# Windowed attention on one TensorE: scores in quarter tiles, the last feed-forward tiles joined, and alternate steps in reverse order

**Profile.** How to read it: one execution, slowest core, us unless ns; L and a number is a source line. 1 busy time by engine, 2 the same in 40 slices (tenths; PEclk the granted TensorE clock), 3 DMA queues, 4 the chain that set the end, 5 groups by cost and what they waited for, 6 DMA issues and landing times. The chain is left out here.

```text
span 1936.2 us, 32989 instructions
## 1 busy us (share of the span) xinstructions
PE 1756.5 (91%) x10180; PEld 925.7 (48%) x10296; DVE 1245.7 (64%) x2763; ACT 1101.5 (57%) x2406; POOL 595.2 (31%) x807
## 2 busy tenths in 40 slices
PE   3579999769999999999999999999999999767996
PEld 3444444334545445454454545545455454423665
DVE  8654544265765857658576585765857657427986
ACT  4733434346665666656665566655666556426773
POOL 1536757321423314133151331413324132220000
PEclk9889999879999999999999999999999999879998
DMA  3643131332120211202122231120211201043110
GB/s 104 184 126 99 49 99 45 95 66 45 22 65 4 61 43 22 63 2 65 42 57 55 68 66 38 27 52 13 65 33 33 44 21 44 1 104 63 44 44 33
DMA packets 74619, 106.74 MB, mean 55 GB/s; under 512 B 8512, under 2 KB 50240, under 8 KB 74304
## 3 DMA queue, kind: packets, MB, share of 16 engines
q1 hardware_dynamic: 72384, 101.82, 20.6%
q0 software_dynamic: 2176, 4.19, 1.4%
HBM read 57.53 MB, written 14.90 MB: 37 GB/s over the span
## 5 line engine op out<-in xcount | busy, mean ns | idle before, releaser
L1864 ACT ACTIVATE norm_work<-masked,neg_top 128x256 f32<-128x256 f32 x512 | 254.5, 499 | 151.5 <-DVE neg_top L1684 82.4
L1964 POOL TENSOR_SCALAR norm_work<-norm_work,inv_sums 128x256 f32<-128x256 f32 x512 | 248.0, 497 | 277.4 <-DVE inv_sums L1692 277.4
L1973 POOL TENSOR_TENSOR wide<-hidden,wide 128x512 bf16<-128x512 f32 x96 | 126.1, 1320 | 581.9 <-ACT wide L1902 581.9
L1684 DVE CUSTOM_DVE_ANT_0 masked<-banks,mask 128x256 f32<-128x256 f32 x496 | 187.7, 418 | 55.9 <-PE banks L1401 54.9
L95 PE MATMUL banks<-oT,layer_parts 128*128 128x512 bf16 (+1 forms) x495 | 189.4, 383 | 5.7 <-DVE oT L1744 4.6
L96 PE MATMUL banks<-oT,layer_parts 128*128 128x512 bf16 (+1 forms) x497 | 189.4, 381 | 2.5 <-DVE oT L1703 1.7
L97 PE MATMUL banks<-oT,layer_parts 128*128 128x512 bf16 (+1 forms) x497 | 189.4, 381 | 0.8
L1418 PE MATMUL banks<-ident,norm_work 128*128 128x128 f32 x1024 | 155.5, 284 | 24.9 <-ACT wide L1871 14.5
L1401 PE MATMUL banks<-kT,q_hat 64*128 64x256 f32 x1024 | 147.5, 408 | 6.2 <-DVE kT L1636 6.2
L1418 PEld LDWEIGHTS banks<-ident,norm_work 128*128 128x128 f32 x1024 | 110.3, 142 | 81.8 <-POOL norm_work L1964 44.6
L1434 PE MATMUL banks<-wide,V 128*64 128x128 f32 x2048 | 143.8, 280 | 0.0
(11 more groups left out here) (321 smaller groups left out, 3596.3 us busy)
## 6 DMA issues: line engine op xcount, KB each, us to landing
halves_swapped<-raw SPq DMA_DIRECT2D x256, 128.0 KB, 2.3
rope<-in_rope SPq DMA_DIRECT2D x64, 256.0 KB, 5.0
late<-in_weights SPq DMA_DIRECT2D x16, 523.0 KB, 5.1
next_layer<-late SPq DMA_DIRECT2D x16, 261.5 KB, 3.7
tk_x<-in_x SPq DMA_DIRECT2D x8, 512.0 KB, 4.1
layer_parts<-lags SPq DMA_DIRECT2D x8, 512.0 KB, 7.8
gate_branch<-ACC SPq DMA_DIRECT2D x8, 512.0 KB, 3.2
x_rows<-in_x SPq DMA_DIRECT2D x8, 512.0 KB, 4.6
```

The lines of the kernel that those rows point to most:

```text
L1684: v.tensor_tensor_reduce(masked(u, e), ps[:, bank, at:at + 2 * WINDOW], mask_first[:, :] if first and w == 0 else mask[:, :], 1.0, -MASKED ...
L1864: f(probs[:, u % (DEEP + 1), e, :], masked(u, e), ACT.Exp, scale=-1.0, bias=neg_top[:, u % DEEP, e:e + 1], accum_out=sums[:, w, h:h + 1]). ...
L1964: g.tensor_scalar(probs[:, u % (DEEP + 1), e, :], probs[:, u % (DEEP + 1), e, :], inv_sums[:, w, 2 * p + e:2 * p + e + 1], 1.0, ALU.mult, ...
L1973: g.tensor_tensor(hh[0:rows, LO, j, :], hidden[0:rows, j % 2, :], hh[0:rows, HI, j, :], ALU.subtract)\
```

**Starting point.**

- time, median of 3: 1940.13 us (1938.51 to 1940.45)
- the profiled execution's own time, and its span: 1938.04 us, 1936.2 us
- TensorE busy: 1756.5 us (91%)
- VectorE, ScalarE, GpSimd busy: 1245.7, 1101.5, 595.2 us
- mean granted TensorE clock: 0.968

**Computes.**

```python
def local_attention(q, k, v):                 # per window of 128 queries: 256 keys
    ...
    bk, bv = (look_around(bk), look_around(bv))          # the window before, and its own
    sim = jnp.einsum('bhwid,bhwjd->bhwij', bq, bk)
    mask = (i < j) | (i > j + WINDOW) | (j == -1)        # i query, j key (absolute)
    sim = jnp.where(mask, -jnp.finfo(sim.dtype).max, sim)
    attn = jax.nn.softmax(sim, axis=-1)
    return jnp.einsum('bhwij,bhwjd->bhwid', attn, bv)

def _layer(x, wqkv, qs, ksc, wo, lg, lb, w1, b1, w2, b2):
    ...
    x = x + o @ wo
    h = shift_token(x)
    h = (h - mu) / jnp.sqrt(var + 1e-05) * lg + lb
    h = h @ w1 + b1                                      # 256 -> 2 * 682
    a, g = jnp.split(h, 2, axis=-1)
    return x + (a * jax.nn.gelu(g, approximate=False)) @ w2 + b2
```

**Change tried.** Scores: each product of 128 queries by 256 keys (64 rows of one head) becomes two, of 64 queries by 192 keys each. They write to the lower and the upper half of the partitions, and with the two heads of a pair there are four in four quarters of the array; the score columns outside are not written. The order on TensorE: steps with odd d run values, turned probabilities, scores; steps with even d stay scores, turned probabilities, values. The feed-forward: the last 42 rows of both branches (gate in rows 64 to 105, the other in rows 0 to 41) come from one product with zero padded weights instead of two, and in the second matrix the high and the low part of the last hidden tile lie side by side in one operand of 106 rows, so that four products with the last tile serve instead of six. VectorE makes the last low part in place of GpSimd; extra loads and zero fills set up the operands.

```diff
--- before.py
+++ after.py
@@ -38,9 +38,12 @@
 INNER = HEADS * HEAD
 WINDOW = 128
 QK_SCALE = 8.0
+HALF = WINDOW // 2
+SEEN = WINDOW + HALF
 FF = 682
 FFT = -(-FF // P)
-FF_LAST = FF - (FFT - 1) * P
+FF_FULL = (FFT - 1) * P
+FF_LAST = FF - FF_FULL
 
 GATE_WEIGHTS = KT * HID + HID + HIDT * DIM
 PIECES = 2 * CHUNKS
...
@@ -1160,6 +1165,11 @@
         ge = sb("ge", [P, 2, CHUNK])
         raw2 = sb("raw2", [P, 2 * PAIRS, CHUNK])
         hidden = sb("hidden", [P, 2, CHUNK])
+
+        hh_last = sb("hh_last", [P, CHUNK], BF16)
+        w2_last = sb("w2_last", [P, 2, DIM], BF16)
+        last_cols = sb("last_cols", [P, FFT + 1])
+        w1_last = sb("w1_last", [P, 2, KT, P], BF16)
         with_cos = sb("with_cos", [P, TILE_SLOTS, CHUNK])
         rk = sb("rk", [P, 2, CHUNK])
         spread = sb("spread", [P, P])
...
@@ -1225,12 +1234,14 @@
         scaled = signal("scaled", KT)
         normed_hi = signal("normed_hi", KT)
         normed_ready = signal("normed_ready", KT)
-        a_done = signal("a_done", FFT)
-        g_done = signal("g_done", FFT)
+        a_done = signal("a_done", FFT - 1)
+        g_done = signal("g_done", FFT - 1)
+        both_done = signal("both_done", 1)
         ge_ready = signal("ge_ready", FFT)
         hidden_ready = signal("hidden_ready", FFT)
         hh_hi = signal("hh_hi", FFT)
-        hh_lo = signal("hh_lo", FFT)
+        hh_lo = signal("hh_lo", FFT - 1)
+        last_lo = signal("last_lo", 1)
         w2_done = signal("w2_done", KT)
         x_out = signal("x_out", KT, credit=KT)
 
...
@@ -1279,6 +1290,18 @@
 
             def load_parts(first, end, signal_sem):
                 load(parts[:, :, first:end], m["next_layer"][:, :, first:end], signal_sem)
+
+            def load_last(layer, weights):
+
+                for kt in range(KT):
+                    for half in range(2):
+                        at = to_w1 + (2 * kt + half) * FF + FF_FULL
+                        load(w1_last[:, :, kt, half * HEAD:half * HEAD + FF_LAST], weights[:, :, at:at + FF_LAST], ffn_in.sem)
+                to = slice(to_w2 + (FFT - 1) * DIM, to_w2 + FFT * DIM)
+                for rows in (slice(0, FF_LAST), slice(HEAD, LAST_ROWS)):
+                    load(w2_last[rows, :, :], weights[0:FF_LAST, :, to], ffn_in.sem)
+                load(last_cols[HEAD:LAST_ROWS, :], a["layer_cols"][layer, 0:FF_LAST, 11:18],
+                     ffn_in.sem)
 
             def load_rope(turn, chunk):
                 for r in range(4):
...
@@ -1394,12 +1420,17 @@
 
                 if d >= EARLY // 2:
                     now(pe, s_masked, n, 4 * (d - EARLY // 2) + 4)
+                pe.sem_inc(m["pe_turn"], 1)
                 for i in range(2):
                     w, p = divmod(2 * d + i, PAIRS)
                     for e in range(2):
                         rows = slice(e * HEAD, (e + 1) * HEAD)
-                        last = mm(ps[:, score_bank(d, e), i * 2 * WINDOW:(i + 1) * 2 * WINDOW], q_hat[rows, p, w * P:(w + 1) * P],
-                                  kT[rows, p, w * P:w * P + 2 * WINDOW], start=True, stop=True)
+                        for half in range(2):
+                            queries = slice(half * HALF, (half + 1) * HALF)
+                            keys = slice(half * HALF, half * HALF + SEEN)
+                            last = mm(ps[queries, score_bank(d, e), i * 2 * WINDOW + keys.start:i * 2 * WINDOW + keys.stop],
+                                      q_hat[rows, p, w * P + queries.start:w * P + queries.stop],
+                                      kT[rows, p, w * P + keys.start:w * P + keys.stop], start=True, stop=True)
                 last.then_inc(s_done.sem, 1)
 
             def first_scores(n, d):
...
@@ -1444,10 +1475,16 @@
 
                 turn_probs(0)
                 for d in range(EARLY // 2, UNITS // 2 + 2):
-                    if d < UNITS // 2:
-                        scores(n, d)
-                    both(turn_probs, 2 * d - 3)
-                    both(weigh_values, 2 * d - 5)
+                    if d % 2 == 0:
+                        if d < UNITS // 2:
+                            scores(n, d)
+                        both(turn_probs, 2 * d - 3)
+                        both(weigh_values, 2 * d - 5)
+                    else:
+                        both(weigh_values, 2 * d - 5)
+                        both(turn_probs, 2 * d - 3)
+                        if d < UNITS // 2:
+                            scores(n, d)
                     if next_made is not None and d >= UNITS // 2:
                         now(pe, s_masked, n)
                         values(next_made, d - UNITS // 2)
...
@@ -1474,10 +1511,16 @@
                 mm(ps[:, 1, :], mean_of[:, :], squares[:, 1, :], start=False, stop=True).then_inc(var_done.sem, 1)
 
             def feed_forward(n, layer, next_made):
+
+                def up_product(bank, weights):
+                    for kt in range(KT):
+                        last = product_of_parts(nc, ps[:, bank, :], lambda r: weights(r, kt), lambda r: normed[:, r, kt, :],
+                                                start=(kt == 0), stop=(kt == KT - 1))
+                    return last
+
                 now(pe, normed_ready, n)
                 pe.wait_ge(ffn_in.sem, layer)
-                for j in range(FFT):
-                    rows = P if j < FFT - 1 else FF_LAST
+                for j in range(FFT - 1):
                     if j >= 2:
                         now(pe, ge_ready, n, j - 1)
                     elif next_made is not None:
...
@@ -1494,34 +1537,36 @@
                             now(pe, raw2_ready, next_made, 7 + j)
                         if j >= 2 and bank >= 4:
                             now(pe, hidden_ready, n, j - 1)
-                        for kt in range(KT):
-                            at = first + j * P
-                            last = product_of_parts(nc, ps[0:rows, bank, :], lambda r: w1[:, r, kt, at:at + rows],
-                                                    lambda r: normed[:, r, kt, :], start=(kt == 0), stop=(kt == KT - 1))
-                        last.then_inc(done.sem, 1)
+                        at = first + j * P
+                        up_product(bank, lambda r, kt: w1[:, r, kt, at:at + P]).then_inc(done.sem, 1)
                     if j == 1 and next_made is not None:
                         spread_norms(next_made, 1)
+                now(pe, hidden_ready, n, FFT - 2)
+                up_product(LAST_BANK, lambda r, kt: w1_last[:, r, kt, :]).then_inc(both_done.sem, 1)
                 if next_made is not None:
                     now(pe, unit_ready, next_made, 3)
 
-                for j in range(FFT):
-                    rows = P if j < FFT - 1 else FF_LAST
+                for j in range(FFT - 1):
                     if j == 2 and next_made is not None:
-                        now(pe, ge_ready, n)
+                        now(pe, ge_ready, n, FFT - 1)
                         first_scores(next_made, 0)
                     if j == 4 and next_made is not None:
                         first_scores(next_made, 1)
                     now(pe, hh_hi, n, j + 1)
                     for ot in range(KT):
                         for r in (HI, LO):
-                            mm(ps[:, 6 + ot, :], w2[0:rows, r, j, ot * P:(ot + 1) * P], hh[0:rows, HI, j, :],
+                            mm(ps[:, 6 + ot, :], w2[:, r, j, ot * P:(ot + 1) * P], hh[:, HI, j, :],
                                start=(j == 0 and r == HI), stop=False)
                 for ot in range(KT):
-                    for j in range(FFT):
-                        rows = P if j < FFT - 1 else FF_LAST
+                    for j in range(FFT - 1):
                         now(pe, hh_lo, n, j + 1)
-                        last = mm(ps[:, 6 + ot, :], w2[0:rows, HI, j, ot * P:(ot + 1) * P], hh[0:rows, LO, j, :],
-                                  start=False, stop=(j == FFT - 1))
+                        mm(ps[:, 6 + ot, :], w2[:, HI, j, ot * P:(ot + 1) * P], hh[:, LO, j, :], start=False, stop=False)
+
+                    now(pe, hh_hi, n)
+                    now(pe, last_lo, n)
+                    for r in (HI, LO):
+                        last = mm(ps[:, 6 + ot, :], w2_last[0:LAST_ROWS, r, ot * P:(ot + 1) * P], hh_last[0:LAST_ROWS, :],
+                                  start=False, stop=(r == LO))
                     last.then_inc(w2_done.sem, 1)
 
             def turn(n, layer, next_layer):
...
@@ -1668,8 +1713,9 @@
                 scale_unit(n + 1, 2)
                 rotate(n + 1, 3)
                 hidden_tile(n, 4)
-                hidden_tile(n, 5)
+                last_hidden_tile(n)
                 scale_unit(n + 1, 3)
+                last_low_part(n)
 
             def attend(n, next_chunk=None, next_layer=None, last_chunk=None, first=False):
 
...
@@ -1745,14 +1791,27 @@
                                            normed[:, HI, kt, :], ALU.add, ALU.subtract).then_inc(normed_ready.sem, 1)
 
```

(68 more changed lines are left out.)

**Outcome.** Slower: a run takes 8.0% more time than it did.

| | |
|---|---|
| before, beside it | 1939.95 us, median of 4 (1938.51 to 1940.45) |
| after | 2095.19 us, median of 4 (2091.38 to 2099.52) |
| ratio | 1.080, 95% interval 1.079 to 1.082 |
| mean granted TensorE clock | 0.924 (0.968 before) |

The change makes the kernel 155 us slower. The way was forecast, and the size was missed: 1996 us, at most 2020.

A forecast was written before the change was run, and what follows sets the result against it. TensorE was taken to set the time; attention 5.3 us a turn more, net of its savings, less 1.7 us from the feed-forward, gave 3.6 us over 16 turns, 56 us slower: 1996 us, range 1968 to 2020.

The forecast's parts named there:

- TensorE sets the time before: Where the change acts, TensorE works through a turn almost without idle time at full granted clock.
- The chain of 3.7 us: Softmax from score start to turning, behind steps 3, 5, 7: about 1.1 us filled, TensorE stops about 2.6 us each.
- 5.3 net: Attention: 5.3 us a turn more, after its own savings are taken off.
- the net 3.6 us a turn: Whole turn: attention 5.3 us more, less 1.7 us from the feed-forward; 56 us slower over 16 turns.
- An idle TensorE could lose some clock besides: TensorE in the new stops: some granted clock might be lost as well; no size given.
- The joined tiles save 1.7 us a turn: Feed-forward: eight products of 512 columns fewer a turn at 0.22 us each, 1.7 us a turn.
- The quarter score tiles save at most 33 us: Score blocks: at most 0.27 us off each 1.1 us block, 2.1 us a turn for eight blocks.
- Fewer changes of tile shape: TensorE in attention: the reverse order saves changes of tile shape, an estimated 1 us a turn.
- The strongest case for a faster kernel: Softmax chain shrinks or starts early, 1 us of each stop remains: savings win 1.5 us a turn, 1916 us; faster 0.06.

The follow-up runs named there:

- a single stop: The changed kernel with only step 5 of each turn in the reverse order; 1967.10 us, ratio to before 1.016.

**Why the direction was right and the size wrong.**

**The main cause of the 155 us is the reversed order of the odd steps.** With the forward order put back the kernel took 1911.6 us instead of 2095.2 us, and with the reversed order as its only change the old kernel took 2110.7 us (one run) instead of 1938.0 us. In the odd steps the scores move to the end of the step, right ahead of the next step's scores, and the turning that needs the softmax of these scores follows one score block and one unit later. The chain between, from the moment VectorE takes up the first unit to its turning, lasts 3.45 us as before (3.44 us). Before, a block of turning, one of values and one of scores covered it.

**The cost has two parts, idle time and half clock.** Against the forward order, the reversed one added 107 us of idle time (61.7 to 168.6 us, first to last score block) and 74 us of busy time for the same products (1157.5 to 1231.7 us), with the mean granted clock of that stretch down from 0.99 to 0.93. Against the kernel before it is 136 us more idle and 21 us more busy time: the new shapes and joined tiles took 53 us of busy time away (1210.4 to 1157.5 us) and gave 29 us of it back as waiting.

Step by step, as the prediction had it:

- *TensorE sets the time before, nearly without idle time and at full clock.* Right: 32.8 us idle in 1243 us, clock 1.00.
- *The chain of 3.7 us will stand nearly bare behind steps 3, 5 and 7, for about 2.6 us of stop each.* Right: on TensorE's timeline of one turn these stops were 2.0, 2.4 and 3.1 us, the short second wait in each counted (1.76 + 0.21, 2.21 + 0.23, 2.85 + 0.23). Moving the scores one block of turning ahead cut the first wait of each to 1.03, 1.02 and 1.83 us, and the kernel to 2001.2 us. The total of idle time forecast, 8.4 us a turn before savings (5.3 net plus 3.1 saved), is 134 us over 16 turns, and 136 us were measured. Much of that agreement is luck: the order made only 107 us of the 136, and the other 29 us are savings that came back as waiting. A turn opens with 3.4 us of waits (0.75, 1.36 and 1.27 us) of which the forward order has 2.7 as well (0.75, 1.36 and 0.55 us). And the net 3.6 us a turn over 16 turns are 58 us, where the prediction wrote 56.
- *An idle TensorE could lose some clock besides.* This is the step that failed: it was named and priced at nothing in the sum. The miss of 99 us (1996 us forecast, 2095.2 us measured) lies in busy time: the forecast had TensorE busy for 77 us less than before (3.1 and 1.7 us a turn saved), and it was busy for 21 us more. Of these 98 us, 74 came with the reversed order, as work at half clock, and the other 24 are savings put too high (77 us forecast, 53 us measured with the forward order). The cause is the stops: when two of the three a turn were filled with repeated score products, which change nothing in the result, half clock followed none of the 32 filled stops and the kernel became 20 us faster with more work in it (2075.2 us). The third stop, of 2.86 us and unfilled, was followed by half clock in all 16 turns, with 16 instructions of values in 1.98 us where the filled ones had 1.09 us. The page "TensorE: Matmul & The Clock Gate" of the Trainium skill (Terms) puts the penalty at the throttled time times one less the clock ratio; by it the 188 us or so of half clock that the reversed order added (some 318 less 130 us, from mean clocks of 0.924 over 2089.4 us and 0.966 over 1910.2 us) would cost 94 us, as an estimate. The traces agree roughly: busy time rose by 74 us.
- *The joined tiles save 1.7 us a turn, 28 us.* Mis-sized: alone they brought 19 us (1919.9 us). The products did go, but TensorE waited 18 us more over the stage for the softmax at the start of a turn (50.4 against 32.8 us of idle time).
- *The quarter score tiles save at most 33 us.* A block did shrink from 1.07 to 0.81 us, start to start, the full quarter. In time they brought 8 us (1919.9 to 1911.6 us): busy time fell by 19 us (1176.4 to 1157.5 us), and 11 us of that came back as idle time (50.4 to 61.7 us), as the chain of the other engines, not TensorE, then ends last in more of the steps. Why busy time fell by 19 us and not by 33 is not shown.
- *Fewer changes of tile shape, an estimated 1 us a turn.* Not separated by a run. By the rows, a joined block of 32 score instructions lasted 1.53 us, where two of 16 need 1.69 us (0.81 from start to start and 0.88 of length), so the two joined blocks of a turn (steps 3 and 4, 5 and 6) saved an estimated 0.3 us. That is little beside the 3.5 us a turn of a single stop.

The strongest case for a faster kernel asked that only 1 us of each stop remain. With stops of 1.0, 1.0 and 1.8 us (the order values, scores, turned probabilities) the kernel still took 2001.2 us, with 71 us more idle time than under the forward order and half clock at the opening of the turns, so the 1916 us named for that case were too low too.

**What to carry to other kernels.**

Before a step is moved on an engine that works in order, take from the timeline how long the other engines need between its result and the step that uses it, and count what stands between the two in the new order; changes of tile shape saved in this way are small beside one uncovered chain. When TensorE is given new stops of some 2 us, price the clock of the work behind them as a term of its own: here it made 74 of the 99 us by which the forecast missed. A saving in front of a chain that already ends close behind is largely given back as waiting, so size it by what is left in that chain, not by the products removed.

**What the runs showed of the hardware.**

- Short stops were enough to lose the clock, though not each time. With three stops of 1.8 to 2.9 us a turn, half clock followed 34 of 48. Where the first two of these were filled with work, it followed all 16 of the third (2.8 to 2.9 us). With a single stop of 2.1 to 2.2 us a turn it followed 7 of 16. Where the stops were shortened, it followed 2 of 16 of some 1.8 us, and none of the 1.0 us waits.
- Several shorter waits close together did it too. Waits of 0.75, 1.36 and 1.27 us within 7 us opened a turn in the reversed order, and half clock came while they lasted or right behind (16 instructions of values in 1.97 us). It came at the opening of all 14 turns between the first and the last. With the forward order, where the third wait was 0.55 us, it came in 4 of 14.
- Repeating score products during two stops, some 3.9 us more of them a turn (twice 3.48 against 1.53 us for a block of scores), made the kernel 20 us faster.
- Products in the four quarters of the array ran side by side: a block of eight of 64 x 64 weights by 192 columns took 0.81 us, where four of 64 x 128 by 256 had taken 1.07 us. One after another, at the pace of the turning (eight instructions of 128 columns in 1.02 us), the sixteen instructions of that block would need an estimated 3 us.
